# Attention scores as three 64-row products with two key blocks side by side on the halves of the array

## What was changed

A step's scores are made by three products of 64 rows for each of the two key blocks, six matmuls in place of four: high x high, high x low and low x high (low x low is no longer made). The first key block is contracted on rows 0 to 63 of the array, the second on rows 64 to 127, in turns, each into its own PSUM bank. So the first half of the partitions holds the even key blocks and the second half the odd ones, each with high and low parts, and the queries' parts lie side by side and twice. The loads follow: four of queries a group in place of two, and four of keys a head in other pieces. The queries' buffers move into columns of the keys' tile that come free. TensorE's loop is unrolled over two heads (12 groups) in place of two groups, so that the addresses of the keys are constants; the loop of loads over heads is unrolled by two.

```diff
--- before.py
+++ after.py
@@ -574,9 +574,10 @@
 def load_queries(sp, scr, front, gi, h):
 
     p = gi % 2
-    for part in range(2):
-        sp.dma_start(front["queries"][p][part * HD:(part + 1) * HD, :].bitcast(F32),
-                     scr["qk"][0, part, ds(h * HD, HD), gi * CH:(gi + 1) * CH]).then_inc(front["q_in"][p], 16)
+    for half in range(2):
+        for part in range(2):
+            sp.dma_start(front["queries"][p][half * HD:(half + 1) * HD, part, :].bitcast(F32),
+                         scr["qk"][0, part, ds(h * HD, HD), gi * CH:(gi + 1) * CH]).then_inc(front["q_in"][p], 16)
 
 
 def load_terms(sp, scr, front, gi, h):
@@ -595,9 +596,20 @@
 
 def load_first_keys(sp, scr, front, i):
 
-    dup, part = i // 2, i % 2
-    sp.dma_start(front["keys"][dup * HD:(dup + 1) * HD, part * TOK:(part + 1) * TOK].bitcast(F32),
-                 scr["qk"][1, part, 0:HD, :]).then_inc(front["k_first"], 16)
+    half, part = i // 2, i % 2
+    sp.dma_start(keys_of(front["keys"], 0, half, part).bitcast(F32),
+                 half_keys(scr, part, slice(0, HD), half)).then_inc(front["k_first"], 16)
+
+
+def keys_of(keys, slot, half, part):
+
+    at = slot * 2 * TOK + part * TOK // 2
+    return keys[half * HD:(half + 1) * HD, at:at + TOK // 2].rearrange("p (c t) -> p c t", t=CH)
+
+
+def half_keys(scr, part, rows, half):
+
+    return scr["qk"][1, part, rows, :].rearrange("p (c j t) -> p c j t", j=2, t=CH)[:, :, half, :]
 
 
 def phase_attention(nc, io, con, scr, front, nxt):
@@ -654,6 +666,20 @@
             for g in range(GROUPS, GROUPS + 2):
                 group(g, g % 2)
 
+        def pair_groups(eng, step):
+
+            def group(g, p, slot):
+                for s in range(9):
+                    step(g, p, s, slot)
+
+            for g in range(2 * NCH):
+                group(g, g % 2, g // NCH)
+            with eng.Fori(1, NH // 2) as i:
+                for k in range(2 * NCH):
+                    group(2 * NCH * i + k, k % 2, k // NCH)
+            for g in range(GROUPS, GROUPS + 2):
+                group(g, g % 2, 0)
+
         def earlier(g, p, s, lag):
 
             back = -((s - lag) // 9)
@@ -678,14 +704,13 @@
                     load_queries(sp, scr, front, gi, h)
                     load_terms(sp, scr, front, gi, h)
 
-                def load_keys(h):
+                def load_keys(h, slot):
                     wait(sp, scored, 9 * NCH * (h - 1))
                     passed(sp, sp_passed)
-                    slot = (h % 2) * 2 * TOK
-                    for dup in range(2):
+                    for half in range(2):
                         for part in range(2):
-                            sp.dma_start(keys[dup * HD:(dup + 1) * HD, ds(slot + part * TOK, TOK)].bitcast(F32),
-                                         scr["qk"][1, part, ds(h * HD, HD), :]).then_inc(k_in, 16)
+                            sp.dma_start(keys_of(keys, slot, half, part).bitcast(F32),
+                                         half_keys(scr, part, ds(h * HD, HD), half)).then_inc(k_in, 16)
 
                 def load_values(h, j):
 
@@ -702,7 +727,7 @@
                     dst = scr["o"][gi * CH:(gi + 1) * CH, ds(h * HD, HD)].rearrange("(a p) c -> p a c", p=P)
                     sp.dma_start(dst, o[gi % 2][:, :, :]).then_inc(o_out[gi % 2], 16)
 
-                def head(h, more=True):
+                def head(h, slot, more=True):
                     for gi in range(NCH):
                         g = NCH * h + gi
                         if not (isinstance(g, int) and g == 0):
@@ -715,16 +740,17 @@
                         if gi == 1 and later:
                             load_values(h, 2)
                         if gi == 1 and more:
-                            load_keys(h + 1)
+                            load_keys(h + 1, 1 - slot)
 
                 for j in range(3):
                     load_values(0, j)
                 sp.dma_start(w_raw[:, :], io["w_proj"].rearrange("p k c -> p (k c)"))\
                     .then_inc(nxt["w_in"], 16)
-                head(0)
-                with sp.Fori(1, NH - 1) as h:
-                    head(h)
-                head(NH - 1, more=False)
+                head(0, 0)
+                with sp.Fori(0, NH // 2 - 1) as pair:
+                    for slot in (1, 0):
+                        head(2 * pair + (1 if slot else 2), slot)
+                head(NH - 1, 1, more=False)
 
                 for s in range(2):
                     sp.wait_ge(o_out[s], 16 * (GROUPS // 2 - 1))
@@ -759,11 +785,11 @@
 
             @block.tensor
             def _(pe):
-                def step(g, p, s):
+                def step(g, p, s, slot):
                     n, qt, c = 9 * g + s, s // 3, s % 3
                     bank = score_ps[(p + s) % 2]
                     if s == 0 and not none(g):
-                        pe.wait_ge(q_in[p], 32 * (g // 2) + 32)
+                        pe.wait_ge(q_in[p], 64 * (g // 2) + 64)
                         wait(pe, k_in, 64 * (g // NCH))
                     if isinstance(g, int) and g == 0 and s == 0:
                         pe.wait_ge(front["k_first"], 64)
@@ -781,12 +807,12 @@
                                              oT[p][:, t * P:(t + 1) * P], con["fold"][:, :], start=True, stop=True)
                         last.then_inc(folded, 1)
                     if not none(g):
-                        slot = ((g // NCH) % 2) * 2 * TOK
-                        for part in range(2):
+                        for i, (qp, kp) in enumerate(((0, 0), (0, 1), (1, 0))):
+                            at = slot * 2 * TOK + kp * TOK // 2 + c * CH
                             for j in range(2):
-                                last = pe.matmul(bank[:, j, 0:CH], qg[p][:, qt * P:(qt + 1) * P],
-                                                 keys[:, ds(slot + (part * TOK + c * KEYS + j * CH), CH)],
-                                                 start=(part == 0), stop=(part == 1))
+                                rows = slice(j * HD, (j + 1) * HD)
+                                last = pe.matmul(bank[:, j, 0:CH], qg[p][rows, qp, qt * P:(qt + 1) * P],
+                                                 keys[rows, at:at + CH], start=(i == 0), stop=(i == 2))
                         last.then_inc(scored, 1)
                     turn = earlier(g, p, s, 11)
                     if turn:
@@ -813,7 +839,7 @@
                                                  start=(kt == 0 and q == 0), stop=(kt == TT - 1 and q == 1))
                             last.then_inc(multiplied, 1)
 
-                groups(pe, step)
+                pair_groups(pe, step)
 
             @block.vector
             def _(v):
@@ -1407,9 +1433,9 @@
         }
 
 
-        keys, small = n.sb("keys", [P, 4 * TOK], F32R), n.sb("queries", [P, 3, CH], F32R)
+        keys, small = n.sb("keys", [P, 4 * TOK], F32R), n.sb("small", [P, 3, CH], F32R)
         front = {
-            "keys": keys, "queries": [small[:, i, :] for i in range(2)],
+            "keys": keys, "queries": [keys[:, TOK + 2 * i * CH:TOK + 2 * (i + 1) * CH].rearrange("p (a c) -> p a c", a=2) for i in range(2)],
             "terms": [n.sb(f"rel{i}", [P, 3, 2 * GRID]) for i in range(2)],
             "q_in": [n.sem(f"at_q_in{i}") for i in range(2)], "rel_in": [n.sem(f"at_rel_in{i}") for i in range(2)],
             "k_first": n.sem("at_k_first"),
```

## The computation

```python
attn = einsum('bqc,bkc->bqk', q * scale, k)                      # 2304 x 2304 a head, 64 terms each
attn = attn + rel_h[..., :, None] + rel_w[..., None, :]
attn = softmax(attn, axis=-1)
out = einsum('bqk,bkc->bqc', attn, v)
```

## Baseline

| | us |
|---|---|
| three runs | 2934.86, 2936.13, 2930.48 |
| span of the profiled execution | 2933.5 |
| TensorE busy (matmul) | 2851.2 (97%) |
| VectorE busy | 1957.9 (67%) |
| ScalarE busy | 1566.9 (53%) |
| GpSimd busy | 1235.5 (42%) |

### Its profile

How to read it: one execution, slowest core, us unless ns; L and a number is a source line. 1 busy time by engine, 2 the same in 40 slices (tenths; PEclk the granted TensorE clock), 3 DMA queues, 4 the chain that set the end, 5 groups by cost and what they waited for, 6 DMA issues and landing times. The chain is left out here.

```text
span 2933.5 us, 61870 instructions
## 1 busy us (share of the span) xinstructions
PE 2851.2 (97%) x18036; PEld 2806.7 (96%) x18036; DVE 1957.9 (67%) x4320; ACT 1566.9 (53%) x3444; POOL 1235.5 (42%) x1467
## 2 busy tenths in 40 slices
PE   5999998999999999999999999898999999999999
PEld 5999997999999999999999999798999999999999
DVE  7632325999999999999999999676434444443443
ACT  4333325888888888888888888533111111111110
POOL 3200005777777777777777777363000001000000
PEclk9999999999999999999999999999999999999999
DMA  5468785132131231231321310496210115210101
GB/s 163 157 195 249 242 237 165 24 73 61 34 70 35 60 72 32 60 72 23 72 62 32 70 35 23 135 301 226 86 47 33 48 48 198 75 48 32 48 17 49
DMA packets 259261, 272.07 MB, mean 93 GB/s; under 512 B 98240, under 2 KB 228800, under 8 KB 256000
## 3 DMA queue, kind: packets, MB, share of 16 engines
q1 hardware_dynamic: 249872, 229.99, 27.2%
q0 software_dynamic: 9328, 41.29, 4.5%
HBM read 172.36 MB, written 98.87 MB: 92 GB/s over the span
## 5 line engine op out<-in xcount | busy, mean ns | idle before, releaser
L753 POOL TENSOR_TENSOR pr_o<-rel 128x384 f32<-128x384 f32 x864 | 707.7, 840 | 238.1 <-DVE max L836 207.8
L886 ACT ACTIVATE pT_hi<-turn_ps 128x384 fp32r<-128x384 f32 x1296 | 566.0, 489 | 189.9 <-PE turn_ps L799 189.9
L846 DVE TENSOR_TENSOR pT_lo<-turn_ps,pT_hi 128x384 fp32r<-128x384 f32 x1296 | 659.1, 550 | 4.0 <-ACT pT_hi L886 2.9
L898 ACT ACTIVATE probs<-probs,negmax 128x768 f32<-128x768 f32 x648 | 608.3, 939 | 8.7 <-DVE negmax L850 8.7
L787 PE MATMUL score_ps<-keys,queries 128*128 (+1 forms) x2592 | 571.3, 341 | 11.8 <-PEq L181 6.7
L799 PE MATMUL turn_ps<-ident,probs 128*128 128x128 f32 x3888 | 531.6, 272 | 3.0 <-DVE pT_lo L846 2.8
L799 PEld LDWEIGHTS turn_ps<-ident,probs 128*128 128x128 f32 x3888 | 463.7, 140 | 27.6 <-DVE pT_lo L846 5.4
L812 PE MATMUL out_ps<-pT_hi,values 128*128 128x384 f32 x1296 | 489.5, 378 | 0.1
L787 PEld LDWEIGHTS score_ps<-keys,queries 128*128 128x128 f32 x2592 | 460.7, 189 | 15.5 <-issue 7.9
L836 DVE CUSTOM_DVE_ANT_0 probs<-score_ps,pr_o 128x768 f32<-128x768 f32 x432 | 411.4, 952 | 92.6 <-POOL pr_o L753 51.4
L812 PE MATMUL out_ps<-pT_lo,values 128*128 128x384 f32 x1296 | 435.2, 336 | 0.0
(11 more groups left out here) (142 smaller groups left out, 4823.3 us busy)
## 6 DMA issues: line engine op xcount, KB each, us to landing
qk_parts<-qkv_parts SPq DMA_DIRECT2D x72, 384.0 KB, 2.7
keys<-qk_parts SPq DMA_DIRECT2D x48, 576.0 KB, 8.8
ml_raw<-in_w_up SPq DMA_DIRECT2D x16, 1152.0 KB, 6.1
ml_raw<-in_w_down SPq DMA_DIRECT2D x16, 1152.0 KB, 5.4
rel_q<-qk_parts POOLq DMA_DIRECT2D x48, 288.0 KB, 4.8
v_parts<-qkv_parts SPq DMA_DIRECT2D x36, 384.0 KB, 3.8
queries<-qk_parts SPq DMA_DIRECT2D x144, 96.0 KB, 2.4
values<-v_parts SPq DMA_DIRECT2D x36, 384.0 KB, 3.5
```

The lines of the kernel that those rows point to most:

```text
L753: last = pool.tensor_tensor(bias[c][:, half * CH:(half + 1) * CH].rearrange("p (a h w) -> p a h w", h=BH, w=BW), rows, cols, ALU.add)
L846: v.tensor_tensor(pT_lo[kt % 6][:, :], turn_ps[kt % 3][:, 0:CH], pT_hi[kt % 6][:, :].bitcast(F32), ALU.subtract).then_inc(lo_done, 1)
L886: act.activation(pT_hi[kt % 6][:, :], turn_ps[kt % 3][:, 0:CH], ACT.Copy).then_inc(hi_done, 1)
L898: act.activation(at, at, ACT.Exp, bias=nmax[tile][:, 0:1], accum_out=sums[p2][:, qt, c:c + 1]).then_inc(exped, 1)
```

## Timing with the edit

New time over old: 1.041, so slower.

The changed kernel takes 3053.57 us (median of four runs, 3052.09 to 3057.12) beside 2934.71 us for the kernel before (median of four runs): 119 us slower, a ratio of 1.041 with a 95% interval of 1.0397 to 1.0422.

A forecast was written before the change was run, and what follows sets the result against it. The prediction took TensorE to set the pace in attention, with VectorE nearly as tight after the change. A saving of 0.08 to 0.09 us in each of 648 steps, about 55 us, took 2935 to 2880 us, range 2825 to 2985.

The forecast's parts named there:

- the two halves run at the same time: Score matmuls in attention: if both array halves run together, streaming takes three times 0.175, or 0.53 us a step.
- the 3160 us of halves that do not overlap: Case for the score matmuls: without any overlap of the array halves, six times 0.175 us makes the kernel 3160 us.
- six weight loads and matmuls have a floor of 0.098 us each: Scores: floor taken from the fold's six 64-column matmuls (0.59 us), so about 0.58 us a step, 0.12 less.
- TensorE is left with 2.03 to 2.06 us a step: Attention step: TensorE's time after the change, from a mean step of about 2.12 us, over 648 steps.
- VectorE becomes nearly as tight: Attention step: VectorE's own work is 1.95 us, so its small gaps stop hiding; gain 0.08 to 0.09 us a step.
- the loads lie off the path: Loads of the changed kernel: claimed to lie off the path; the sum subtracts only the 55 us.
- The way to the other side: Case of a slower kernel, shown by no row, given about a quarter; its description is cut from the prediction's text.

## Looking back

### Why the prediction was wrong

It forecast 2880 us, 55 faster, with 2825 to 2985 as the range; the kernel took 3053.57 us.

The main cause of the 119 us: TensorE passes from matmuls of 128 rows to pairs of 64 rows and back in each of the 648 steps, and at each passage it fetches no weights ahead and starts late. With four score matmuls of 128 rows put back and all else of the change kept (layout, loads, loops; the scores are then not the reference's), the kernel took 2949.08 us, so the half rows cost 104.5 us net, 0.16 us a step. Streaming did fall, from four times 0.175 to three times 0.17 us, or by about 0.18; so a visit to the half rows, in and out, costs 0.34 us. The gaps in the timeline say the same: about 0.09 us lost ahead of the scores, 0.11 behind their first pair, 0.09 ahead of the turns and 0.06 in them, which is 0.35. The time rises with the number of visits. With the scores of two steps made in one visit where possible, 10 visits in 18 steps in place of 18, the kernel took 2995.52 us; with the third pair moved behind the turns, so 36 visits in 18 steps, it took 3323.39 in one run. Why a passage is late is less certain than its price: late weights are seen beside it (they were loaded 0.17 us ahead before, and together with their matmuls now), but no run shows that they are the cause.

- That the two halves run at the same time: right. The second and third pair started 0.17 us apart, the spacing of single matmuls before. So the 3160 us of halves that do not overlap did not come.
- That six weight loads and matmuls have a floor of 0.098 us each: the kernel before shows one for matmuls of 128 rows. Six turns, of 128 columns, took 0.57 us, 0.095 each, and the six of the fold, of half as many columns, were no shorter with 0.59, or 0.098 each. Carried over to the half rows it was wrong, but not what turned the sign. The pairs came every 0.17 us, 0.087 a matmul, and the loads of the first pair, one for each half, both start at 1001.86; so the saving was 0.18 us a step and not 0.12.
- That TensorE is left with 2.03 to 2.06 us a step: the step that failed. A mean step of 2.12 less 0.12 is 2.00, so this allows 0.03 to 0.06 us for going between full and half array. No run shows such a term, and no row of the kernel before held a matmul of another row count. The runs showed 0.34 us in its place, about six times the upper figure and nearly twice what the pairs save, and that decided the sign.
- That VectorE becomes nearly as tight, at that step of TensorE: it did not come to that. From 900 to 1200 us VectorE's busy time fell from 276.11 to 257.45 us, and from 450 to 1750 us it waited 116.5 us for scores in place of 23.4.
- That the loads lie off the path: no run tested them alone, but it fits. With full rows put back and the changed loads kept, TensorE made 2752 matmuls from 500 to 900 us, beside 2753 before, and everything in the change other than the half rows costs only 14 us. The prediction left out the longer loop, where most of these lie. There TensorE stops four times, 2.4 to 3.3 us each in the two traces, once per pass of the loop over two heads, and behind some of the stops its granted clock was lower (0.57 of full speed in the 4 us behind the first, with full rows). That the stops belong to the jump back over this loop was not tested.
- The way to the other side, at about a quarter, of which the prediction says that no row shows it: the result did come out on that side, and the range, up to 2985 us, ended below it. The runs show the price of a passage, but not its mechanism. The first scores start 0.27 us behind the start of the last product, whose record lasts 0.34, so by these records, whose ends are modelled, TensorE does not wait until the product is over; and part of the loss lies behind the first matmuls of a passage, not ahead of them (0.11 us behind the first pair, 0.06 in the turns). What the records do show is weights that are not fetched ahead: loads began 0.17 us ahead of their matmuls before, and together with them after.
- The name in the list of waits misleads here. In the changed kernel it gives VectorE's maximum as what ended 123.9 us of the loader's idle time ahead of the scores. With full rows, and the same waits in the program, that was 7.4 us; and the kernel that made two steps' scores in one visit, and so asked for both score buffers at once, was 58 us faster, not slower. The time was lost in the passage.

### What to carry to other kernels

Small matmuls on parts of the array can pay only where what one visit saves is more than its passages cost: here a visit of 0.52 us of streaming saved 0.18 us and cost 0.34. No kernel here got there; with two steps' scores in one visit it was still 46 us slower than with full rows in the same program. Count the passages between row counts before the matmuls, and gather the small ones if they stay; but look at who lives on the order, since making two steps' scores together won 58 us where the passages alone promised 98, as later turns then waited for ScalarE and VectorE. If an estimate hangs on a price that no row shows, let the range reach to the price at which the sign turns, and beyond.

### What was unexpected of the hardware

The price of a passage shows on both sides of it and in instructions that were not changed: the turns grew from 0.57 to 0.63 us and the products with what follows from 0.78 to 0.87 us. A visit of a single pair is dearer still: the second visit in a step cost 0.42 us (one run), and its one pair held TensorE for 0.38 us. And TensorE, in a loop of some 250 us of work, stopped four times, 10.0 us in all, once per pass, with no wait of the program in sight. The DMA queue for instructions moved 130 packets, 35 in the kernel before with its loop over two groups; whether the stops come from there was not tested.
